# Masked attention: softmax sums inverted and scaled by quarters, two copies and one subtraction moved; the first rotary chunk in another order

## The chip, the core and the metric

The kernel runs on one core of one Trainium2 chip. The metric is the device time of one execution in microseconds (us). Three runs of the kernel before gave 1503.94, 1508.62 and 1511.71 us, median 1508.62 us.

A core has five instruction queues that run on their own and meet only at semaphores: TensorE (PE, with PEld for its weight loads), VectorE (DVE), ScalarE (ACT), GpSimd (POOL) and SyncE (SP), which issues transfers.

## The reference

Four residual layers over 4096 rows (2 batches of 2048) of width 512:

```
x = x + rotary_cross_attention(layernorm(x), ctx)   # 16 heads of 64, 128 keys, tanh cap, causal
x = x + quantised_ffn(layernorm(x))                 # one scale over all of x
x = x + masked_cross_attention(layernorm(x), ctx)   # 16 heads of 32, 128 keys
x = x + routed_experts(x)                           # expert by argmax of a softmax
```

The change touches the first and the third. The third computes for each row and head

```
scores = jnp.einsum('bhqd,bhkd->bhqk', Q, K) / math.sqrt(DV)
scores = jnp.where(mask, jnp.asarray(1e-09, scores.dtype), scores)
attn = jax.nn.softmax(scores, axis=-1)
ctx = jnp.einsum('bhqk,bhkd->bhqd', attn, V)
return ctx @ Wo.T + bo
```

## The kernel before

Each layer is a stage with a block per engine. The order on each engine is the order in which its block was written; nothing is scheduled later.

**Masked stage** (`masked_and_expert_stage`). It works on 32 tiles of 128 rows. `plan(n)` names the uses of four PSUM banks (`bank`) in the order in which TensorE fills them; use number u takes bank u modulo 4 and waits until the engine that reads use u-4 has freed it. The scores of one tile, 16 heads by 128 keys, have four more banks of their own (`score_ps`), single: the next tile's `scores` wait for all of this tile's exponentials.

A tile's softmax goes by quarters h = 0 to 3 of four heads. VectorE puts 1e-9 where the mask says (L1997) and takes the negated row maxima (L2003), for quarters 0 and 1 apart and for 2 and 3 in one piece of twice the length; the pair is `find_tops`. ScalarE exponentiates each head and adds up its row (`exponentials`, L1858). VectorE inverts the sums (`invert`, L2013), GpSimd scales the probabilities (`scale`, L1808), TensorE turns them (`turn_probs`, L2224: PT0 to PT3) and ScalarE copies them out of the bank (`turned_probs`, L1852). Then TensorE weighs the values (`weigh`, W); ScalarE and VectorE split the result into a high part (`attn_high`, L1865) and a low part (`attn_low`, L2023), and `output` (O) multiplies the parts by the output weights.

Beside that every step prepares a later tile: VectorE normalises its rows (`norm_stats` L1970 to L1975, `norm_row` L1982), with the power -0.5 on GpSimd between them (`deviation`, L1795); TensorE turns them (T), ScalarE and VectorE split them (`x_high` L1844, `x_low` L1988), TensorE projects the queries of the next pair of tiles (Qa, Qb, `project` L2153 to L2155), and ScalarE copies those out (`queries`, L1848). VectorE adds a finished output to its rows (`add_out`, L2019) and takes their statistics (`row_stats`, L2029).

The step order before: TensorE does Qa, PT2 and PT3 of the tile before, Qb, O, T, PT0 and PT1, W, next scores. ScalarE does exponentials 0, Qa, exponentials 1, PT2 and PT3, Qb, exponentials 2 and 3, the high rows, the high attention, PT0 and PT1. In the last chunk T comes earlier in the step.

**Rotary stage**. It works on 16 chunks of 256 rows, each with four units of four heads. TensorE projects a unit (`project`, L430) into one of two banks; VectorE rotates it in five instructions (`rotate_begin` L821 and L822, `rotate_end` L826, L827, L836) of which the first two free the bank. Scores, `exponentials` (a tanh pass L742 and an exponential pass L744), a causal mask on VectorE for the first chunk of each batch (L848), sums of the heads (`sums`, L1089) and values (`values`) follow. When all four units are summed, VectorE inverts the sums in five instructions (L973 to L981); `spread` (L1103) spreads the inverses over the heads' columns, into banks that the next chunk's first two projections held before. The inverses and the rotation share the buffer `swapped`. The first chunk (`first`) has an order of its own.

## Time and profile before

| | us |
|---|---|
| median of three runs | 1508.62 |
| profiled execution | 1507.56 |
| its span, first to last instruction | 1505.8 |
| TensorE busy | 1436.9 (95%) |
| VectorE busy | 1195.9 (79%) |
| ScalarE busy | 883.0 (59%) |
| GpSimd busy | 507.5 (34%) |

The span is what the trace shows; 1.8 us of the execution lie outside it. The rotary stage runs to about 610 us, the quantised layer to about 880 us, the masked one to about 1256 us, the experts to the end. Matmuls are pipelined and their ends are modelled: short ones start about 0.11 us apart and are shown 0.27 us long, so TensorE's busy time overstates what it needs. On the other engines an instruction that depends on nothing before it can start up to 0.1 us before its neighbour's shown end. "Busy" shares over the whole span mix stages, so the stretches of the two stages are looked at by themselves.

### The profile page before, as it was taken

How to read it: one execution, taken by the hardware profiler on the slowest of the kernel's cores; microseconds unless marked ns; L12 is line 12 of the kernel's file. 1: busy time of each engine (PE TensorE's matmuls, PEld its weight loads, DVE VectorE, ACT ScalarE, POOL GpSimd, SP SyncE). 2: the span in 40 equal slices, each digit the busy share in tenths (PEclk: the TensorE clock that was granted, in tenths of full speed). 3: DMA queues.
4: the chain of work that ended last, by engine and by line, in shares of the span. 5: the costliest groups of instructions: out<-in, count | busy, mean ns of one | idle time of the engine just before them, and what ended most of it. 6: DMA issues, size and time to landing. Idle time of an engine off the chain costs nothing. (4 is left out here: it accounts for less than half of the span.)

```text
span 1505.8 us, 30244 instructions
## 1 busy us (share of the span) xinstructions
PE 1436.9 (95%) x10610; PEld 1077.7 (72%) x10634; DVE 1195.9 (79%) x2517; ACT 883.0 (59%) x2090; POOL 507.5 (34%) x474
## 2 busy tenths in 40 slices
PE   7899999999999999899998998999999999998996
PEld 5677777777777777644443467888888877776885
DVE  6678787887887666688879977888888897786775
ACT  2444444444444443765568746889898887763342
POOL 0122222222222221200003744555555654764333
PEclk9999999999999999999999999999999999999998
DMA  8511111110111101132206610000000025225641
GB/s 295 184 47 45 45 45 45 46 41 8 44 36 36 45 8 77 46 154 125 107 1 251 273 41 3 3 2 2 3 4 3 3 75 204 103 99 185 204 148 57
DMA packets 47809, 118.36 MB, mean 79 GB/s; under 512 B 9422, under 2 KB 15950, under 8 KB 46032
## 3 DMA queue, kind: packets, MB, share of 16 engines
q1 hardware_dynamic: 42016, 100.03, 18.8%
q0 software_dynamic: 5680, 16.85, 2.9%
q8 instruction: 67, 1.10, 0.3%
q14 instruction: 46, 0.38, 0.1%
HBM read 78.90 MB, written 39.80 MB: 79 GB/s over the span
## 5 line engine op out<-in xcount | busy, mean ns | idle before, releaser
L1858 ACT ACTIVATE c_probs<-c_score,c_minus_top 128x128 f32<-128x128 f32 x512 | 180.3, 372 | 39.0 <-DVE c_minus_top L2003 34.4
L1808 POOL TENSOR_TENSOR c_probs<-c_probs,c_recip 128x512 f32<-128x512 f32 (+1 forms) x96 | 126.1, 1328 | 154.5 <-DVE c_recip L2013 154.5
L700 POOL TENSOR_TENSOR a_attn_lo_parts<-a_attn,a_attn_hi_parts 128x512 fp32r<-128x512 f32 x64 | 80.6, 1293 | 201.5 <-ACT a_attn_hi_parts L762 201.5
L758 ACT COPY a_attn<-a_pv_ps 128x512 f32<-128x512 f32 x64 | 36.6, 572 | 148.7 <-PE a_pv_ps L1064 148.7
L1478 POOL TENSOR_TENSOR xres<-xres,b_delta 128x512 f32<-128x512 f32 x24 | 48.3, 2027 | 208.9 <-DVE b_delta L1535 208.9
L1858 ACT ACTIVATION_READ_ACCUMULATOR c_probs<-c_score,c_minus_top 128x1 f32 x512 | 107.8, 210 | 0.0
L430 PE MATMUL a_bank<-a_x_hi_parts,a_wq_hi 128*128 128x256 f32 x512 | 106.8, 290 | 0.3 <-PEq L445 0.3
L696 POOL TENSOR_TENSOR a_x_lo_parts<-a_x_full,a_x_hi_parts 128x512 fp32r<-128x512 f32 x30 | 38.0, 1290 | 195.4 <-ACT a_x_hi_parts L733 195.4
L430 PE MATMUL a_bank<-a_x_lo_parts,a_wq_hi 128*128 128x256 f32 x512 | 103.2, 283 | 0.0
L430 PE MATMUL a_bank<-a_x_hi_parts,a_wq_lo 128*128 128x256 f32 x512 | 103.0, 283 | 0.0
L1032 PE MATMUL a_bank<-a_wo_hi,a_attn_hi_parts 128*128 128x512 f32 x248 | 99.4, 401 | 0.0
L727 ACT ACTIVATE a_x_full<-a_bank,a_shift,a_gain 128x256 f32<-128x256 f32 x60 | 30.2, 555 | 116.9 <-PE a_bank L422 116.9
L1034 PE MATMUL a_bank<-a_wo_hi,a_attn_lo_parts 128*128 128x512 f32 x248 | 98.1, 396 | 0.0
L1033 PE MATMUL a_bank<-a_wo_lo,a_attn_hi_parts 128*128 128x512 f32 x248 | 98.0, 395 | 0.0
L2540 ACT CAST d_xT_hi<-c_score 128x512 fp32r<-128x512 f32 x67 | 39.3, 587 | 99.2 <-PE c_score L2783 89.1
L1997 DVE COPY_PREDICATED_SCALAR c_score<-c_masks,c_tiny 128x512 f32 (+1 forms) x96 | 89.1, 928 | 5.5 <-issue 4.2
L1306 ACT ACTIVATE b_silu<-b_gate,ahead_scale 128x512 f32<-128x512 f32 x88 | 60.2, 684 | 56.6 <-PE b_gate L1400 55.9
L742 ACT ACTIVATE a_probs<-a_score_ps 128x1024 f32<-128x1024 f32 x64 | 65.6, 1026 | 44.2 <-PE a_score_ps L1049 44.2
L1400 PE MATMUL b_gate<-b_xT,ahead_gateT 128*128 128x512 bf16 x339 | 87.4, 379 | 3.2 <-ACT b_xT L1283 2.7
L1341 DVE SCALAR_TENSOR_TENSOR b_hidden<-b_up,ahead_scale,b_silu 128x512 f32<-128x512 f32 x88 | 65.8, 747 | 30.7 <-PE b_up L1400 27.4
L1400 PE MATMUL b_up<-b_xT,ahead_upT 128*128 128x512 bf16 x340 | 88.9, 379 | 0.4
L430 PEld LDWEIGHTS a_bank<-a_x_hi_parts,a_wq_hi 128*128 128x128 f32 x512 | 78.9, 190 | 13.7 <-issue 6.3
(358 smaller groups left out, 4306.6 us busy)
## 6 DMA issues: line engine op xcount, KB each, us to landing
hidden<-b_hidden SPq DMA_DIRECT2D x5, 2816.0 KB, 8.1
b_hidden<-hidden SPq DMA_DIRECT2D x5, 2816.0 KB, 11.9
xres<-in_x SPq DMA_DIRECT2D x8, 1024.0 KB, 14.3
d_we<-in_we SPq DMA_DIRECT2D x8, 1024.0 KB, 6.6
xres<-in_w_gate_up SPq DMA_DIRECT2D x7, 1024.0 KB, 5.4
d_got<-rows SPq DMA_DIRECT2D x20, 258.0 KB, 2.8
xres<-rows SPq DMA_DIRECT2D x19, 258.0 KB, 2.9
a_rot<-in_rot SPq DMA_DIRECT2D x16, 256.0 KB, 3.1
```

Of the source, the lines that this page charges most:

```text
L430: last = nc.tensor.matmul(out[:, i, :], w[:, k, cols], x[:, k, :], start=(j == 0 and i == 0), stop=(j == len(products) - 1 and i == 1))
L700: nc.gpsimd.tensor_tensor(of_spread(attn_lo, g), of_spread(attn, g), of_spread(attn_hi, g), ALU.subtract).then_inc(attn_lo_ready, 1)
L742: nc.scalar.activation(buf, score_ps[:, p % 2], ACT.Tanh, scale=1.0 / (DH0 ** 0.5 * GROK)).then_inc(capped, 1)
L1032: nc.tensor.matmul(out, hi, w_hi, start=first, stop=False)
L1033: nc.tensor.matmul(out, hi, w_lo, start=False, stop=False)
L1034: return nc.tensor.matmul(out, lo, w_hi, start=False, stop=last)
L1306: nc.scalar.activation(silu[:, u % RING, :], gate_ps[:, u % RING, :], ACT.Silu, scale=gate_scale[:, i:i + 1]).then_inc(silu_ready, 1)
L1341: nc.vector.scalar_tensor_tensor(hidden[:, n % KEPT, i, :], up_ps[:, u % RING, :], up_scale[:, i:i + 1], silu[:, u % RING, :], ALU.mult, A ...
L1400: last = nc.tensor.matmul(ps[:, u % RING, :], w[:, k, i * P:(i + 1) * P], xT[:, n % 2, k, :], start=(k == 0), stop=(k == KB - 1))
L1808: nc.gpsimd.tensor_tensor(part, part, recip[:, t % 2, heads].unsqueeze(2).to_broadcast([P, SCALED[half], KEYS]), ALU.mult).then_inc(scaled, 1)
L1858: last = nc.scalar.activation(probs[:, t, at, :], score_ps[:, h, g, :], ACT.Exp, bias=minus_top[:, h, g:g + 1], accum_out=total[:, t, at:a ...
L1997: ch.step(nc.vector.copy_predicated(part, masks[:, j, t, :].unsqueeze(1).to_broadcast(shape), tiny[:].unsqueeze(2).to_broadcast(shape)))
```

## The change

In the masked stage the unit of four steps becomes the quarter. ScalarE signals after every quarter's exponentials instead of every second; VectorE inverts the sums of four heads at a time, four times a tile; GpSimd scales four heads at a time, each piece after its own inverse. In the second half of the tile the two inverses stand behind `add_out` and behind `row_stats`. TensorE turns quarters 2 and 3 of the tile before (PT2, PT3) directly behind the scores, ahead of Qa, each with a wait for its own scaled piece; the banks are dealt in that order; ScalarE copies them ahead of its first exponentials. VectorE takes the low part of the attention (`attn_low`) at the end of the step, behind `x_low`, instead of between the first two maxima of the next.

In the first rotary chunk the next chunk's rows are turned ahead of the scores of unit 2; ScalarE copies and splits them ahead of the exponentials of unit 2; TensorE projects the next chunk's unit 0 ahead of the sums of units 2 and 3, and VectorE rotates it ahead of inverting the sums, with a wait because of the shared buffer. The other 15 chunks keep their order.

```diff
@@ -765,13 +765,10 @@
                     if "Q2" in s:
                         exponentials(n, b, 1)
                         raw(0)
-                    if first:
-                        exponentials(n, b, 2)
                     if "X0" in s:
                         x_turned(n + 1, 0, use("X0").full, use("X0").out)
                     if "Q2" in s and not first:
                         exponentials(n, b, 2)
-                    if "Q2" in s and not first:
                         raw(1)
                         exponentials(n, b, 3)
@@ -779,6 +776,7 @@
                         x_high(0, use("X0").emptied[1])
                         x_high(1, use("X1").emptied[1])
                     if first:
+                        exponentials(n, b, 2)
                         raw(1)
                         exponentials(n, b, 3)
...
@@ -968,6 +966,11 @@
                         mask(n, 3)
                     if "O0" in s:
                         add_out(1)
+                    if first:
+                        dve.wait_ge(ld_rot, 16 * (n + 1))
+                        rotate_begin(*queries(0, n + 1))
+                        rotate_end(n + 1, 0, use("Q0").emptied[1])
+                        dve.wait_ge(q_ready, (n + 1) * UNITS + 1)
...
                     if "X0" in s:
-                        dve.wait_ge(ld_rot, 16 * (n + 1))
-                        for g in range(2):
+                        if not first:
+                            dve.wait_ge(ld_rot, 16 * (n + 1))
+                        for g in range(1 if first else 0, 2):
                             rotate_begin(*queries(g, n + 1))
                             rotate_end(n + 1, g, use(f"Q{g}").emptied[1])
...
                         project(begin("Q3"), 3)
                     if first:
                         sums(0)
-                        scores(n, b, 2)
...
                         turn_x(begin("X0"), 0, xn)
                     if first:
                         turn_x(begin("X1"), 1, xn)
+                        scores(n, b, 2)
                         sums(1)
                         scores(n, b, 3)
                     elif "Q2" in s:
@@ -1165,20 +1169,21 @@
                         scores(n, b, 3)
                     if "Q2" in s:
                         values(n, b, 1)
-                    if first:
-                        sums(2)
                     if "X0" in s and not first:
                         turn_x(begin("X1"), 1, xn)
                     if "O0" in s:
                         output(1)
-                    if "Q2" in s and not first:
+                    if first:
+                        pe.wait_ge(x_lo_ready, 2 * (n + 2))
+                        project(begin("Q0"), 0)
+                    if "Q2" in s:
                         sums(2)
-                    if "Q2" in s:
                         sums(3)
+                    if "X0" in s and not first:
+                        pe.wait_ge(x_lo_ready, 2 * (n + 2))
+                        project(begin("Q0"), 0)
                     if "X0" in s:
-                        pe.wait_ge(x_lo_ready, 2 * (n + 2))
-                        for g in range(2):
-                            project(begin(f"Q{g}"), g)
+                        project(begin("Q1"), 1)
...
-                order = ("Qa", "PT2", "PT3", "Qb", "O", "T", "PT0", "PT1", "W") if left(n) else ("T", "PT2", "PT3", "O", "L", "PT0", "PT1", "W")
+                order = ("PT2", "PT3", "Qa", "Qb", "O", "T", "PT0", "PT1", "W") if left(n) else ("T", "PT2", "PT3", "O", "L", "PT0", "PT1", "W")
...
-                def scale(tile, t, half):
-                    pool.wait_ge(recip_ready, 2 * tile + half + 1)
-                    for at in range(half * HALF, (half + 1) * HALF, SCALED[half]):
-                        heads = slice(at, at + SCALED[half])
-                        part = probs[:, t % 2, heads, :]
-                        nc.gpsimd.tensor_tensor(part, part, recip[:, t % 2, heads].unsqueeze(2).to_broadcast([P, SCALED[half], KEYS]),
-                                                ALU.mult).then_inc(scaled, 1)
+                def scale(tile, t, h):
+                    pool.wait_ge(recip_ready, 4 * tile + h + 1)
+                    heads = slice(QUADS * h, QUADS * h + QUADS)
+                    part = probs[:, t % 2, heads, :]
+                    nc.gpsimd.tensor_tensor(part, part, recip[:, t % 2, heads].unsqueeze(2).to_broadcast([P, QUADS, KEYS]),
+                                            ALU.mult).then_inc(scaled, 1)
...
+                        first = isinstance(n, int) and tile == 0
                         if t < NT:
                             scale(tile, t, 0)
-                        first = isinstance(n, int) and tile == 0
+                            scale(tile, t, 1)
                         if first:
                             add_bias(2 * NT)
-                            scale(tile, t, 1)
+                            scale(tile, t, 2)
+                            scale(tile, t, 3)
...
                         if t < NT and not first:
-                            scale(tile, t, 1)
+                            scale(tile, t, 2)
+                            scale(tile, t, 3)
...
-                    if h % 2:
-                        last.then_inc(exped, 1)
+                    last.then_inc(exped, 1)
...
+                        if "PT2" in s:
+                            for h in (2, 3):
+                                turned_probs(here(f"PT{h}").full, here(f"PT{h}").out, t - 1, h)
                         if t < NT and not second:
                             exponentials(tile, t, 0)
...
-                        if "PT2" in s:
-                            for h in (2, 3):
-                                turned_probs(here(f"PT{h}").full, here(f"PT{h}").out, t - 1, h)
...
-                def invert(tile, t, half):
-                    heads = slice(half * HALF, (half + 1) * HALF)
-                    dve.wait_ge(exped, 2 * tile + half + 1)
+                def invert(tile, t, h):
+                    heads = slice(QUADS * h, QUADS * h + QUADS)
+                    dve.wait_ge(exped, 4 * tile + h + 1)
...
                             find_tops(tile, j, t, 0)
-                            attn_low(use(n, j, t - 1, "W"), tile - 2)
                             find_tops(tile, j, t, 1)
                             if not left(n):
                                 x_low(tile + 2 * NT, j, t, use(n, j, t, "T").out)
-                            mask_scores(tile, j, t, 2)
                             invert(tile, t, 0)
-                            take_tops(2)
+                            find_tops(tile, j, t, 2)
+                            invert(tile, t, 1)
                         if s["N"]:
                             norm_stats(tile + 2 * NT + 1, (t + 1) % 2)
                         if "O" in s:
                             add_out(use(n, j, t, "O"), tile - 2)
+                        invert(tile, t, 2)
                         if s["N"]:
                             norm_row(tile + 2 * NT + 1, (t + 1) % 2)
                         if "O" in s:
                             row_stats(use(n, j, t, "O"), tile - 2)
-                        invert(tile, t, 1)
+                        invert(tile, t, 3)
                         if left(n):
                             x_low(tile + 2 * NT, j, t, use(n, j, t, "T").out)
+                        if "W" in s:
+                            attn_low(use(n, j, t, "W"), tile - 1)
...
+                        if "T" in s and not left(n):
+                            turn_x(tile + 2 * NT, t, begin(here("T")))
+                        if isinstance(n, int) and n == LAST and t == NT:
+                            pe.wait_ge(exped, 4 * TILES - 2)
+                            gate(2, score_bank[0]).then_inc(experts.out_full, 1)
+                        if "PT2" in s:
+                            for h in (2, 3):
+                                pe.wait_ge(scaled, 4 * (tile - 1) + h + 1)
+                                turn_probs(here(f"PT{h}"), t - 1, h)
                         if "Qa" in s:
                             if t == 0:
                                 pe.wait_ge(freed["dve"], use(n, j, -1, "T").emptied[1])
                             project(begin(here("Qa")), 1 - j, 2 * t)
-                        if "T" in s and not left(n):
-                            turn_x(tile + 2 * NT, t, begin(here("T")))
-                        if isinstance(n, int) and n == LAST and t == NT:
-                            pe.wait_ge(exped, 2 * TILES - 1)
-                            gate(2, score_bank[0]).then_inc(experts.out_full, 1)
-                        if "PT2" in s:
-                            pe.wait_ge(scaled, SCALES * tile)
-                            for h in (2, 3):
-                                turn_probs(here(f"PT{h}"), t - 1, h)
...
                             for h in (0, 1):
-                                pe.wait_ge(scaled, SCALES * tile + h + 1)
+                                pe.wait_ge(scaled, 4 * tile + h + 1)
```

Line numbers move by up to seven from before to after. VectorE in a masked tile, from the low rows to the last maxima, before:

```order
L1988 TENSOR_TENSOR c_x_lo_parts<-c_bank,c_x_hi_parts 128x4x128
L1996 MEMSET c_held 128x1
L1997 COPY_PREDICATED c_score<-c_masks,c_tiny 128x512
L2003 TENSOR_REDUCE c_minus_top<-c_score 128x4
L2023 TENSOR_TENSOR c_attn_lo_parts<-c_bank,c_attn_hi_parts 128x512
L1996 MEMSET c_held 128x1
L1997 COPY_PREDICATED c_score<-c_masks,c_tiny 128x512
L2003 TENSOR_REDUCE c_minus_top<-c_score 128x4
L1996 MEMSET c_held 128x1
L1997 COPY_PREDICATED c_score<-c_masks,c_tiny 128x1024
L2013 RECIPROCAL c_recip<-c_total 128x8
L2003 TENSOR_REDUCE c_minus_top<-c_score 128x8
```

and with the change:

```order
L1991 TENSOR_TENSOR c_x_lo_parts<-c_bank,c_x_hi_parts 128x4x128
L2026 TENSOR_TENSOR c_attn_lo_parts<-c_bank,c_attn_hi_parts 128x512
L1999 MEMSET c_held 128x1
L2000 COPY_PREDICATED c_score<-c_masks,c_tiny 128x512
L2006 TENSOR_REDUCE c_minus_top<-c_score 128x4
L1999 MEMSET c_held 128x1
L2000 COPY_PREDICATED c_score<-c_masks,c_tiny 128x512
L2006 TENSOR_REDUCE c_minus_top<-c_score 128x4
L2016 RECIPROCAL c_recip<-c_total 128x4
L1999 MEMSET c_held 128x1
L2000 COPY_PREDICATED c_score<-c_masks,c_tiny 128x1024
L2006 TENSOR_REDUCE c_minus_top<-c_score 128x8
```

`c_attn_lo_parts` has moved ahead of the first mask, and the first inverse ahead of the third mask. The inverses are of four sums (128x4) instead of eight.

VectorE in the second half of a masked tile, from the last maxima to the next low rows, before:

```order
L2003 TENSOR_REDUCE c_minus_top<-c_score 128x8
L1970 BN_STATS c_stats<-xres 128x6
L1972 MEMSET c_held 128x1
L1973 BN_AGGR c_mv<-c_stats 128x2
L1975 TENSOR_SCALAR c_var<-c_mv 128x1
L2019 TENSOR_TENSOR xres<-c_bank,xres 128x512
L1982 TENSOR_SCALAR c_xn<-xres,c_mv,c_rstd 128x512
L2029 BN_STATS seen_stats<-xres 128x6
```

and with the change:

```order
L2006 TENSOR_REDUCE c_minus_top<-c_score 128x8
L2016 RECIPROCAL c_recip<-c_total 128x4
L1973 BN_STATS c_stats<-xres 128x6
L1975 MEMSET c_held 128x1
L1976 BN_AGGR c_mv<-c_stats 128x2
L1978 TENSOR_SCALAR c_var<-c_mv 128x1
L2022 TENSOR_TENSOR xres<-c_bank,xres 128x512
L2016 RECIPROCAL c_recip<-c_total 128x4
L1985 TENSOR_SCALAR c_xn<-xres,c_mv,c_rstd 128x512
L2032 BN_STATS seen_stats<-xres 128x6
L2016 RECIPROCAL c_recip<-c_total 128x4
```

Three inverses stand where one (the next row) stood; the second of the three is directly ahead of the normalised rows, `c_xn`.

VectorE in the first rotary chunk, from the causal masks on, before:

```order
L848 TENSOR_TENSOR a_probs<-a_probs,a_causal 128x4x128 x3
L973 RECIPROCAL a_swapped<-a_sum_ps 128x256
L975 CAST a_recip<-a_swapped 128x256
L977 SCALAR_TENSOR_TENSOR a_swapped<-a_recip,a_pick,a_swapped 128x256
L979 CAST a_recip<-a_swapped 128x256
L981 SCALAR_TENSOR_TENSOR a_recip<-a_recip,a_pick,a_swapped 128x256
L821 TENSOR_TENSOR a_q<-a_bank,a_rot 128x512
L822 TENSOR_TENSOR a_by_sine<-a_bank,a_rot 128x512
```

and with the change:

```order
L846 TENSOR_TENSOR a_probs<-a_probs,a_causal 128x4x128 x3
L819 TENSOR_TENSOR a_q<-a_bank,a_rot 128x512
L820 TENSOR_TENSOR a_by_sine<-a_bank,a_rot 128x512
L824 MEMSET a_held 128x1
L825 STREAM_SHUFFLE a_swapped<-a_by_sine 128x512
L834 TENSOR_TENSOR a_q<-a_q,a_swapped 128x512
L976 RECIPROCAL a_swapped<-a_sum_ps 128x256
L978 CAST a_recip<-a_swapped 128x256
L980 SCALAR_TENSOR_TENSOR a_swapped<-a_recip,a_pick,a_swapped 128x256
L982 CAST a_recip<-a_swapped 128x256
L984 SCALAR_TENSOR_TENSOR a_recip<-a_recip,a_pick,a_swapped 128x256
```

The five instructions that rotate the next chunk's unit 0 now stand ahead of the five that invert the sums.

## Rows read from the trace of the kernel before

**Rows 1.** Stretches: PE, PEld, DVE, ACT, POOL busy (count), granted clock, DMA.

```profile
948.00:1225.50 277.50, 271.45 (x3121) 236.25 (x3121) 247.68 (x544) 248.06 (x1040) 151.05 (x132) 1.00 0.03 8
70.60:74.00 3.40, 3.40 (x18) 3.40 (x17) 2.41 (x5) 0.00 (x0) 0.00 (x0) 0.50 0.00 0
```

**Rows 2.** Waits in 950 to 1225 us: total us, times, longest.

```profile
ACT c_probs L1858 <- DVE c_minus_top L2003: 25.3, 26, 1.1
...
PEld c_score L2177 <- ACT c_probs L1858: 5.8, 17, 0.4
```

**Rows 3.** ScalarE in one masked tile: start, length, line, op, tiles, idle before.

```profile
1078.41 0.37 ACT L1858 ACTIVATE c_probs<-c_score,c_minus_top 128x128 f32<-128x128 f32 x1 [1.06 <-DVE c_minus_top L2003]
...
1079.80 0.48 ACT L1848 ACTIVATE c_q<-c_bank,c_q_bias 128x256 f32<-128x256 f32 x1
...
1081.80 1.08 ACT L1852 COPY c_probsT<-c_bank 128x512 f32<-128x512 f32 x2
...
1082.74 0.52 ACT L1848 ACTIVATE c_q<-c_bank,c_q_bias 128x256 f32<-128x256 f32 x1
...
1083.27 0.37 ACT L1858 ACTIVATE c_probs<-c_score,c_minus_top 128x128 f32<-128x128 f32 x1
...
1086.03 0.62 ACT L1844 CAST c_x_hi_parts<-c_bank 128x512 fp32r<-128x512 f32 x1
```

**Rows 4.** VectorE in the same tile.

```profile
1075.92 0.69 DVE L1988 TENSOR_TENSOR c_x_lo_parts<-c_bank,c_x_hi_parts 128x512 fp32r<-128x512 f32 x1 [0.27 <-ACT c_x_hi_parts L1844]
...
1076.90 0.75 DVE L1997 COPY_PREDICATED_SCALAR c_score<-c_masks,c_tiny 128x512 f32 x1
...
1077.69 0.69 DVE L2003 TENSOR_REDUCE c_minus_top<-c_score 128x4 f32<-128x512 f32 x1
...
1078.30 0.68 DVE L2023 TENSOR_TENSOR c_attn_lo_parts<-c_bank,c_attn_hi_parts 128x512 fp32r<-128x512 f32 x1
...
1080.30 1.28 DVE L1997 COPY_PREDICATED_SCALAR c_score<-c_masks,c_tiny 128x1024 f32 x1
...
1081.95 0.20 DVE L2013 RECIPROCAL c_recip<-c_total 128x8 f32<-128x8 f32 x1 [0.36 <-ACT c_probs L1858]
...
1082.07 1.17 DVE L2003 TENSOR_REDUCE c_minus_top<-c_score 128x8 f32<-128x1024 f32 x1
...
1084.17 0.69 DVE L2019 TENSOR_TENSOR xres<-c_bank,xres 128x512 f32<-128x512 f32 x1
...
1084.91 0.55 DVE L1982 TENSOR_SCALAR c_xn<-xres,c_mv,c_rstd 128x512 f32<-128x512 f32 x1
```

**Rows 5.** GpSimd in the same tile.

```profile
1082.23 2.04 POOL L1808 TENSOR_TENSOR c_probs<-c_probs,c_recip 128x512 f32<-128x512 f32 x2 [3.36 <-DVE c_recip L2013]
...
1084.33 0.55 POOL L1795 TENSOR_TENSOR c_rstd<-c_var,c_minus_half 128x1 f32<-128x1 f32 x1
```

**Rows 6.** GpSimd and VectorE at the start of the masked stage.

```profile
892.50 1.29 POOL L1801 TENSOR_TENSOR xres<-xres,masked_bo 128x512 f32<-128x512 f32 x1
...
892.57 1.50 DVE L1982 TENSOR_SCALAR c_xn<-xres,c_mv,c_rstd 128x512 f32<-128x512 f32 x1 [0.67 <-POOL c_rstd L1795]
```

**Rows 7.** First rotary chunk, engine by engine: the same columns.

```profile
60.57 1.02 ACT L742 ACTIVATE a_probs<-a_score_ps 128x1024 f32<-128x1024 f32 x1 [3.00 <-PE a_score_ps L1049]
...
65.18 2.49 POOL L696 TENSOR_TENSOR a_x_lo_parts<-a_x_full,a_x_hi_parts 128x512 fp32r<-128x512 f32 x2 [7.62 <-ACT a_x_hi_parts L733]
...
68.99 0.64 PE L1089 MATMUL a_sum_ps<-a_probs,a_sum_to 128*32 128x256 f32 x8 [3.25 <-DVE a_probs L848]
...
69.70 1.76 DVE L973 RECIPROCAL a_swapped<-a_sum_ps 128x256 f32<-128x256 f32 x1 [0.76 <-PE a_sum_ps L1089]
...
72.67 0.48 DVE L981 SCALAR_TENSOR_TENSOR a_recip<-a_recip,a_pick,a_swapped 128x256 bf16<-128x256 bf16 x1
...
74.27 0.69 DVE L821 TENSOR_TENSOR a_q<-a_bank,a_rot 128x512 f32<-128x512 f32 x1 [1.12 <-PE a_bank L430]
...
79.08 0.61 PE L1103 MATMUL a_bank<-a_recip,a_pick_heads 128*128 128x256 bf16 x4
```

More of the change, by code:

```diff
@@ L1739, in masked_and_expert_stage @@
         total, recip = sb("total", [P, 2, H1]), sb("recip", [P, 2, H1])
-        HALF = H1 // 2
-        SCALED = [QUADS, HALF]
-        SCALES = sum(HALF // width for width in SCALED)
         LAST = NC - 1
@@ L2062, in first_step @@
                     invert(0, 0, 0)
+                    invert(0, 0, 1)
                     norm_row(2 * NT, 0)
@@ L2066, in first_step @@
                     add_values(1)
-                    invert(0, 0, 1)
+                    invert(0, 0, 2)
+                    invert(0, 0, 3)
                     for i in range(TOPS):
@@ L2071, in first_step @@
                     invert(1, 1, 0)
+                    invert(1, 1, 1)
                     x_low(2 * NT, 0, 0, use(0, 0, 0, "T").out)
@@ L2097, in body @@
                             find_tops(tile, j, t, 0)
-                            attn_low(use(n, j, t - 1, "W"), tile - 2)
                             find_tops(tile, j, t, 1)
@@ L2171, in scores @@
                     if not (isinstance(tile, int) and tile == 0):
-                        pe.wait_ge(exped, 2 * tile)
+                        pe.wait_ge(exped, 4 * tile)
                     at = slice(t * P, (t + 1) * P)
@@ L2295, in body @@
                         if isinstance(n, int) and n == LAST and t == NT:
-                            pe.wait_ge(exped, 2 * TILES)
+                            pe.wait_ge(exped, 4 * TILES)
                             gate_turn(TPC)
```

## The prediction

> **What bounds the kernel now.** I read the busy shares by stretch first, then the waits of the masked stage, then one masked tile engine by engine, then the first rotary chunk.
>
> The stretch from 948.0 to 1225.5 us holds 26 masked tiles: 277.50 / 26 = 10.67 us a tile [rows 1]. No engine is full in it by need: VectorE and ScalarE are each busy 9.5 us a tile, GpSimd 5.8, TensorE 10.4 by modelled ends and its weight loads 9.1. The waits say why: once a tile ScalarE stands still for the first maxima, 25.3 us in 26 waits, while TensorE, in 17 tiles, waits for ScalarE's last exponentials before the next scores [rows 2]. So a tile is a loop: scores, mask, maxima, exponentials, next scores. ScalarE idles 1.06 us at its start and then works without a break from 1078.41 to 1086.03, copies of PT2 and PT3 (0.94 us up to the next start) included [rows 3]. VectorE meanwhile spends 0.6 us on the attention's low part between two maxima, and waits 0.36 us with its first inverse for the second quarter's exponentials, although the third maxima, for which exponentials 2 wait, stand behind that inverse [rows 4].
>
> In the first rotary chunk TensorE has nothing to do for 3.25 us ahead of the last sums [rows 7], and soon after runs from 70.6 to 74.0 us at the lower of its two clock levels, 1.2 GHz (granted 0.50) [rows 1]. Beyond that chunk it does not wait in this stage, so what it gains there stays gained.
>
> **The change part by part.** The masked tile first. Take as zero the start of ScalarE's copy of the high rows (L1844), the first thing behind the last exponentials. The new loop goes along VectorE:
>
> 1. copy 0.62 [rows 3] and a hop of 0.03: low rows start at 0.65;
> 2. low rows, then attention's low part: two instructions that depend on nothing new start 0.61 apart (maxima 1077.69 to 1078.30 [rows 4]), so the first mask starts at 0.65 + 1.22 = 1.87;
> 3. mask to maxima 0.79, maxima to exponentials 0 0.72 (1077.69 [rows 4] to 1078.41 [rows 3]): 3.38;
> 4. exponentials 0 last 1.39 (to 1079.80), the signal 0.15 (1081.80 [rows 3] to 1081.95 [rows 4]): inverse 0 at 4.92;
> 5. inverse to the next instruction 0.12, long mask 1.28 and 0.04, long maxima 1.17 and 0.03 [rows 4]: exponentials 2 at 7.56;
> 6. exponentials 2 and 3, 1083.27 to 1086.03, 2.76 [rows 3]: 10.32.
>
> A tile thus takes 10.32 instead of 10.67: 0.35 less, and over 26 tiles 9.1 us. The five tiles outside the stretch, with other orders and other work on VectorE, I take at nothing, each within 0.35 us of it: 1.8 us either way.
>
> What stands beside the loop. ScalarE: its own way to exponentials 2 is 3.38 + 1.39 + 0.5 (queries) + 1.39 + 0.53 = 7.2, 0.4 us ahead of 7.56. The copies of PT2 and PT3 go into the idle 1.06 us, which the later first mask even lengthens by 0.24: 0.94 us of them costs nothing while those two turns come in time. They do: the last signal is at 0.15, inverse 3 at 0.18 to 0.38, GpSimd 0.08 later, half of 2.04 for four heads [rows 5], so PT3's piece is ready at 1.5, and the old first mask, which waited for the scores, began 1.63 after this copy: TensorE is through the scores only then, and PT2 still comes first. If that cover went, TensorE would stand still behind the scores with both projections, the output and the next scores queued behind it. The two more inverses are 0.12 us each of VectorE, in time in which it waits anyway (0.27 us for the high rows [rows 4]); inverse 1 sits behind the long maxima, inverse 2 and 3 behind sums that are ready. GpSimd's scaling grows from 2.04 + 1.90 to 4 times 1.02: nothing on an engine that is idle for 45% of the tile. The four-bank deal: PT2 now takes the bank that the low rows free at 0.65 + 0.69 = 1.34, before the scores end; the rest is freed earlier than it is asked for.
>
> TensorE needs at most its busy 271.45 / 26 = 10.44 us a tile and at least its weight loads' 9.09 [rows 1]. Ends being modelled, each of the five or so waits in a tile hides 0.1 us and more in that 10.44; I take 10.1, below the loop. At 10.44 the gain would be 0.23 a tile, 6.0 us.
>
> One place has hardly any margin: the normalised rows (L1982). Count from the start of the long maxima. Before, `add_out` starts 2.10 later [rows 4]; inverse 1 makes it 2.22, inverse 2 follows at 2.83, ends at 3.03, and GpSimd's third piece starts 0.08 later, at 3.11. The normalised rows wait for GpSimd's power: inverse 1 at 1.09 to 1.29, second piece 1.37 to 2.39, power 0.06 later and 0.55 long [rows 5], a hop of 0.03, so they start at 3.03. The two begin 0.08 us apart, and that they disturb each other the trace shows once: where GpSimd had begun 0.07 us earlier, this instruction took 1.50 us instead of 0.55 [rows 6, 4]. In the order now computed VectorE is first and GpSimd gives way, for which it has room. The Trainium skill has the rule in "SBUF — State Buffer", section "SBUF: two separate sides": VectorE and GpSimd share a port pair under an exclusive lock, and whichever starts first keeps it for its whole instruction while the other stops. The 1.50 us agree; by that rule the 0.08 us decide between the forecast and the first rival below.
>
> Now the rotary chunk. The exponentials of unit 2 (a pass of 1.02 from 60.57 and one a little longer, 2.1 us) go behind the copies of the next rows, so the low parts end 2.1 us earlier, at 65.18 + 2.49 - 2.1 = 65.6 [rows 7]. TensorE projects unit 0 from there to 68.6, in the old hole, and the sums of units 2 and 3 follow at about the old time; unit 1 comes next instead of second next. But VectorE is late next: it rotates first, four instructions of 0.7 like that at 74.27, 2.9 us from 68.7 on; then the inverses, 69.70 to 72.67 + 0.48, 3.45 long, to 75.1; then two more of the rotation free the second bank at 76.4. Only then can the spreading start, which was at 79.08 [rows 7]: 2.7 us earlier. Bounds: 3.25 and half of the 3.4 us at the low clock [rows 1], together 5.0, if VectorE cost nothing; 1.0 if TensorE's new wait ahead of the spreading, some 1.8 us, brings the low clock back; nothing if VectorE's longer chain eats it all. I take 2.7, the one worked out from rows.
>
> Sum, on the profiled execution of 1507.56 (span 1505.8 and 1.8 outside): 1507.56 - 9.1 - 2.7 = 1495.8. The median of the runs lies 1.06 above that execution, so 1497.
>
> **The rivals.**
>
> *The normalised rows lose the port.* If GpSimd's third piece is first, they end 0.95 us later (1.50 against 0.55 [rows 6, 4]). Behind them VectorE has the statistics, inverse 3, low rows, attention's low part and the next mask. Ready for the low rows it would be at 3.03 + 0.47 + 0.61 + 0.12 = 4.23, and they start at 1.20 + 2.76 + 0.65 = 4.61, so 0.38 is absorbed and the loop grows by 0.57 to 10.89: 0.22 more than before, 5.7 us over 26 tiles. With the rotary gain 1507.56 + 5.7 - 2.7 = 1510.6, as a median 1511.6: slower. It ends there from a hold of 0.83 us on (0.38 + 0.35 + 2.7 / 26). For it: 0.08 us of margin. Against: by count VectorE is first, and each tile repeats the same count.
>
> *TensorE is the bound.* 10.44 a tile: 1507.56 - 6.0 - 2.7 = 1498.9, as a median 1500. For it: the granted clock is full (1.00) and the busy row nearly so [rows 1]. Against: that busy time is modelled.
>
> *The rotary part gives nothing.* VectorE or the clock gives the 2.7 back: 1498.5, as a median 1499.5. For it: its chain there grows by a rotation. Against: the spreading waits for the second projection, which comes earlier.
>
> *The loop does not shorten.* Some other order, say the low part of the attention waiting for its high part, keeps the tile at 10.6: 1507.56 - 1.8 - 2.7 = 1503.1, as a median 1504. Against: ScalarE's high attention ends before VectorE needs it.
>
> **How the numbers follow.** Forecast 55%, port lost 18%, TensorE 12%, rotary nothing 9%, loop unchanged 6%. The forecast alone lies in 1493 to 1501 (five outer tiles 1.8, rotary 1.0 to 5.0). The range reaches down to 1491, for a loop that TensorE lets run at 10.2, and up to 1509, which leaves out most of the port's case. Half a per cent, 7.5 us, is about what a measurement of this kernel can tell from no change: faster is below 1501, slower above 1516. Below 1501 lie the forecast and most of the TensorE and rotary cases: 0.67. Between lie the loop unchanged and most of the port's case: 0.25. Above: 0.08, if the port is lost and more follows.
>
> **What the new profile would show.** Scores 10.3 us apart. ScalarE: no idle time but before the first exponentials and a little before exponentials 2, both ended by the maxima. VectorE: low rows still waiting for the high rows; normalised rows 0.55 long, where 1.5 would be the first rival; GpSimd's third piece a few tenths over 1.02. TensorE: no wait at PT3. First chunk: no hole before the last sums, spreading near 76.4, and after it every start some 2.7 us earlier. What would make it wrong: normalised rows above 1 us in the steady tiles, TensorE waiting at PT3 for GpSimd, or scores without a wait for exponentials.

## The result and the profile after

The changed kernel takes 1500.74 us (median of 8 runs, 1498.43 to 1501.79) beside 1507.48 for the kernel before (8 runs, 1503.94 to 1511.71): a ratio of 0.9957, 95% interval 0.9944 to 0.9969, or 6.7 us less. The forecast was 1497, with 1491 to 1509 as its range. The profiled execution has a span of 1498.9 us, 6.9 less than before's 1505.8. These 6.9 us are a sum of larger pieces, by the starts of the same instructions in the two traces. Not all of them come from the change: TensorE's lower clock (1.2 GHz, granted 0.50) falls into other places in the two executions.

| from | to | before | after | difference |
|---|---|---|---|---|
| 0 | first spreading of the rotary stage | 79.08 | 76.09 | -3.0 |
| there | first masked scores | 816.26 | 819.10 | +2.8 |
| first masked scores | scores of the fifth tile (4 steps) | 52.56 | 48.85 | -3.7 |
| there | scores of the 31st tile (26 steps) | 277.60 | 270.73 | -6.9 |
| there | scores of the last tile (1 step) | 12.09 | 12.07 | 0.0 |
| scores of the last tile | first turned rows of the experts | 19.10 | 24.15 | +5.1 |
| there | end of the span | 249.11 | 247.91 | -1.2 |

First the stretches of the changed kernel, in the columns of [rows 1]: the first rotary chunk up to its spreading, the 26 steps of the masked loop, and four short stretches in which TensorE had its lower clock: two ahead of the masked stage, one in its first tiles, one in the last tile.

```profile
59.00:76.10 17.10, 14.68 (x129) 10.20 (x122) 11.84 (x25) 9.96 (x14) 2.50 (x2) 1.00 0.06 16
944.00:1214.80 270.80, 267.39 (x3124) 235.06 (x3124) 251.48 (x597) 248.06 (x1041) 162.96 (x159) 1.00 0.03 8
793.90:800.70 6.80, 5.62 (x14) 2.04 (x15) 6.13 (x11) 6.80 (x5) 0.00 (x0) 0.50 0.00 0
879.20:882.60 3.40, 3.40 (x9) 2.69 (x10) 2.54 (x7) 1.56 (x1) 0.63 (x2) 0.50 1.00 364
906.50:909.90 3.40, 3.32 (x36) 2.59 (x38) 1.09 (x7) 1.17 (x2) 3.40 (x4) 0.50 0.00 0
1230.80:1234.20 3.40, 3.40 (x15) 3.21 (x16) 1.78 (x4) 1.32 (x3) 2.90 (x4) 0.50 0.52 202
```

270.73 / 26 = 10.41 us a tile where it was 10.67. The kernel before had, in its first masked tiles, three times the low clock of the changed one; the rotary part alone (e_rotary, below), whose masked stage is the old one, had as much as the changed kernel. First two stretches of before, then two of e_rotary:

```profile
906.90:913.70 6.80, 6.48 (x53) 5.79 (x52) 3.88 (x11) 1.48 (x3) 3.99 (x4) 0.50 0.01 2
941.00:944.40 3.40, 3.40 (x11) 2.73 (x10) 3.04 (x4) 3.37 (x14) 1.57 (x2) 0.50 0.00 0
...
907.00:910.30 3.30, 3.08 (x38) 2.41 (x36) 0.89 (x4) 1.17 (x2) 3.30 (x3) 0.50 0.00 0
941.00:944.40 3.40, 3.40 (x21) 2.67 (x19) 2.95 (x8) 3.38 (x15) 2.59 (x3) 1.00 0.00 0
```

e_rotary's first four steps take 50.30 us (895.54 to 945.84), between before's 52.56 and the changed kernel's 48.85. So of the 3.7 us some 2.3 go with the clock and some 1.4 with the change.

Back to the loop. The waits of that stretch (us in total, times, longest) answer to [rows 2].

```profile
ACT c_probs L1862 <- DVE c_minus_top L2006: 19.4, 39, 0.6
DVE c_x_lo_parts L1991 <- ACT c_x_hi_parts L1848: 7.7, 26, 0.3
DVE c_recip L2016 <- ACT c_probs L1862: 4.4, 26, 0.2
PEld c_score L2184 <- ACT c_probs L1862: 4.3, 17, 0.3
```

ScalarE waited once a tile for maxima before, 1.1 us at the longest; now it waits more often and shorter, 0.6 at most. One steady tile on VectorE, ScalarE and GpSimd, in the columns of [rows 3], answers to [rows 3 to 5]:

```profile
1078.28 0.62 ACT L1848 CAST c_x_hi_parts<-c_bank 128x512 fp32r<-128x512 f32 x1
...
1078.94 0.69 DVE L1991 TENSOR_TENSOR c_x_lo_parts<-c_bank,c_x_hi_parts 128x512 fp32r<-128x512 f32 x1 [0.30 <-ACT c_x_hi_parts L1848]
...
1080.15 0.75 DVE L2000 COPY_PREDICATED_SCALAR c_score<-c_masks,c_tiny 128x512 f32 x1
...
1081.66 0.37 ACT L1862 ACTIVATE c_probs<-c_score,c_minus_top 128x128 f32<-128x128 f32 x1
...
1083.20 0.18 DVE L2016 RECIPROCAL c_recip<-c_total 128x4 f32<-128x4 f32 x1 [0.17 <-ACT c_probs L1862]
1083.30 1.28 DVE L2000 COPY_PREDICATED_SCALAR c_score<-c_masks,c_tiny 128x1024 f32 x1
...
1085.88 0.37 ACT L1862 ACTIVATE c_probs<-c_score,c_minus_top 128x128 f32<-128x128 f32 x1 [0.59 <-DVE c_minus_top L2006]
...
1087.01 0.55 POOL L1797 TENSOR_TENSOR c_rstd<-c_var,c_minus_half 128x1 f32<-128x1 f32 x1
...
1087.59 0.55 DVE L1985 TENSOR_SCALAR c_xn<-xres,c_mv,c_rstd 128x512 f32<-128x512 f32 x1
1087.69 1.34 POOL L1809 TENSOR_TENSOR c_probs<-c_probs,c_recip 128x512 f32<-128x512 f32 x1
...
1088.63 0.62 ACT L1848 CAST c_x_hi_parts<-c_bank 128x512 fp32r<-128x512 f32 x1
```

Counted from 1078.28, the six steps of the forecast stand at 0.66, 1.87, 3.38, 4.92, 7.60 and 10.35; they were forecast at 0.65, 1.87, 3.38, 4.92, 7.56 and 10.32. The normalised rows start 0.10 ahead of GpSimd's third piece and keep their 0.55 us; the piece gives way and takes 1.34 instead of 1.04.

The rotary chunk, in the same columns, answers to [rows 7]:

```profile
68.15 1.09 PE L1093 MATMUL a_sum_ps<-a_probs,a_sum_to 128*32 128x256 f32 x16
...
74.66 0.68 DVE L819 TENSOR_TENSOR a_q<-a_bank,a_rot 128x512 f32<-128x512 f32 x1
...
76.09 0.60 PE L1107 MATMUL a_bank<-a_recip,a_pick_heads 128*128 128x256 bf16 x4 [1.73 <-DVE a_by_sine L820]
```

The hole ahead of the last sums is gone, a wait of 1.73 us for the rotation has come ahead of the spreading, and the clock stays up (1.00 to 76.10, where before it was 0.50 from 70.6 to 74.0).

What cost 5.1 us is the last tile. The same columns, the changed kernel from the last scores on:

```profile
1226.84 1.17 PE L2184 MATMUL c_score<-c_keys,c_q 32*128 32x128 f32 x32
...
1227.46 0.69 DVE L2026 TENSOR_TENSOR c_attn_lo_parts<-c_bank,c_attn_hi_parts 128x512 fp32r<-128x512 f32 x1 [0.47 <-ACT c_attn_hi_parts L1868]
1228.07 0.69 DVE L2620 CUSTOM_DVE_ANT_0 c_bank<-c_bank,router_bg 128x512 f32<-128x512 f32 x1
...
1229.85 0.69 ACT L2553 ACTIVATE masked_bv<-c_bank,d_minus_best 128x512 f32<-128x512 f32 x1 [1.44 <-DVE d_minus_best L2625]
...
1230.68 1.05 PE L2167 MATMUL c_bank<-ident,c_xn 128*128 128x128 f32 x4 [2.66 <-ACT masked_bv L2553]
...
1232.62 0.59 ACT L1856 COPY c_probsT<-c_bank 128x512 f32<-128x512 f32 x1 [1.99 <-PE c_bank L2231]
...
1233.95 0.37 ACT L1862 ACTIVATE c_probs<-c_score,c_minus_top 128x128 f32<-128x128 f32 x1
```

And the kernel before in the same place:

```profile
1237.53 0.70 DVE L2613 CUSTOM_DVE_ANT_0 c_bank<-c_bank,router_bg 128x512 f32<-128x512 f32 x1
...
1237.59 1.17 PE L2177 MATMUL c_score<-c_keys,c_q 32*128 32x128 f32 x32
...
1240.15 0.66 PE L2160 MATMUL c_bank<-ident,c_xn 128*128 128x128 f32 x4 [1.38 <-ACT masked_bv L2546]
...
1240.71 0.37 ACT L1858 ACTIVATE c_probs<-c_score,c_minus_top 128x128 f32<-128x128 f32 x1 [0.62 <-DVE c_minus_top L2003]
```

In the last two tiles VectorE also does a step of the router (`gate_top`), and TensorE's next turning needs the bank that ScalarE frees after that step. The moved low part of the attention now stands ahead of it and waits 0.47 us for its high part. The router's step starts 1.23 us after the scores instead of 0.06 ahead of them, TensorE's turning 3.84 after them instead of 2.56; TensorE stands idle for 2.66 us instead of 1.38, and the clock is low from 1230.80 on (the stretch above), so that the turning takes 1.05 us instead of 0.66. Exponentials 0 follow 7.11 us behind the scores instead of 3.12.

### The profile page after: what moved, and what is told of

It is laid out like the page before. It is cut to its first block and busy times, and to the rows that moved or that the text cites. A ratio compares the mean times of both kernels' runs of the same rounds, so it can differ in the third digit from the quotient of the medians.

```text
span 1498.9 us, 30421 instructions
## 1 busy us (share of the span) xinstructions
PE 1433.3 (96%) x10634; PEld 1074.0 (72%) x10634; DVE 1196.6 (80%) x2581; ACT 882.8 (59%) x2090; POOL 521.3 (35%) x506
## 5 line engine op out<-in xcount | busy, mean ns | idle before, releaser
L1809 POOL TENSOR_TENSOR c_probs<-c_probs,c_recip 128x512 f32<-128x512 f32 x128 | 141.1, 1106 | 135.8 <-DVE c_recip L2016 132.0
L1862 ACT ACTIVATION_READ_ACCUMULATOR c_probs<-c_score,c_minus_top 128x1 f32 x512 | 111.8, 218 | 0.0
```

Of the source, the lines that this page charges most:

```text
L1809: nc.gpsimd.tensor_tensor(part, part, recip[:, t % 2, heads].unsqueeze(2).to_broadcast([P, QUADS, KEYS]), ALU.mult).then_inc(scaled, 1)
L1862: last = nc.scalar.activation(probs[:, t, at, :], score_ps[:, h, g, :], ACT.Exp, bias=minus_top[:, h, g:g + 1], accum_out=total[:, t, at:a ...
```

## The experiments

**Half of the change each: e_masked and e_rotary.** The one keeps the first rotary chunk as it was, the other the masked stage.

> The masked part alone (quarters, turns, low part); the first rotary chunk as before. Theory (the two parts add up, and what the rotary part gave was taken back before the masked stage by TensorE's clock): first masked scores at 895.3 us as before, the loop 10.41 us a tile as after, the end of the stage as after; about 1507.5 - (10.75 - 5.0) = 1501.7 us, within 1 us of the changed kernel. Rival (the rotary part's 3 us are in the changed kernel's time somewhere): 1503.7 us.

Measured: 1503.49 us, ratio to before 0.9981 (0.9971 to 0.9990), 2.9 us less by the ratio; the rival's 1503.7 was right.

> The rotary part alone; masked tiles as before. Theory (the clock takes it back): the spreading near 76.1 us and all later starts 3.0 us earlier up to about 790 us, then low-clock stretches of TensorE at about 794 (longer than before) and 879 us, first masked scores at 895.2, and a time within 0.6 us of before. Rival (the gain stays, and the loss in the changed kernel belongs to the masked part or to chance): first masked scores at 892.3, 1504.5 us.

Measured: 1505.59 us, ratio 0.9989 (0.9979 to 1.0000), 1.7 us less by the ratio, with 2.7 forecast; the two medians lie only 0.7 apart (1505.59 and 1506.26), and the interval reaches to no gain. The two parts add up to 4.6, with 6.7 measured for both, which the intervals allow. Its trace looks as the theory has it: low stretches at 794.3 and 879.6 and the first masked scores at 895.54, where before had 895.34. Still the theory that the clock takes the rotary gain back falls. Here are the low-clock stretches of the masked part alone, where the program is the old one until the masked stage:

```profile
796.40:803.20 6.80, 5.73 (x14) 2.04 (x15) 6.13 (x12) 6.80 (x5) 0.00 (x0) 0.50 0.00 0
881.70:885.10 3.40, 3.40 (x9) 2.69 (x9) 2.61 (x7) 1.48 (x1) 0.56 (x2) 0.50 1.01 388
```

They are the changed kernel's, with no rotary change. The kernel before, profiled, had half of the first and not the second:

```profile
797.60:801.00 3.40, 2.61 (x7) 0.94 (x8) 2.92 (x6) 3.40 (x4) 0.00 (x0) 0.50 0.00 0
879.20:882.60 3.40, 2.77 (x16) 2.35 (x17) 2.45 (x10) 2.99 (x5) 0.66 (x4) 1.00 0.42 161
```

So nothing shows the +2.8 us ahead of the masked stage to be an effect of the change: one profiled execution of the old code had 6.8 us more of the lower clock there than another, and came from its spreading to the masked stage 2.95 us later (819.21 against 816.26). With equal stretches the rotary gain is kept: first masked scores at 895.54 with the rotary part alone, 897.60 with the masked part alone, 2.1 us apart, as their spreadings are (76.29 and 78.39). The other way round, e_best (below), whose program up to the masked stage is the changed kernel's, had before's short stretches, and its first masked scores come at 893.34, 2.0 ahead of before's.

**ScalarE's copies in the last tiles: e_last.**

```
-                        if "PT2" in s:
+                        if "PT2" in s and left(n):
...
                             queries(1 - j, 2 * t + 1, here("Qb").full, here("Qb").out)
+                        if "PT2" in s and not left(n):
+                            for h in (2, 3):
+                                turned_probs(here(f"PT{h}").full, here(f"PT{h}").out, t - 1, h)
```

> The changed kernel, but in the last two tiles (no queries to project) ScalarE's copies of the second half's turned tiles stand behind exponential 1 again, as in before. Theory (these copies hold exponential 0 of the last tile, since TensorE turns there only after the rows whose bank the router frees): exponential 0 starts about 3.1 us after that tile's scores instead of 7.1, everything behind it 4 us earlier, no low-clock stretch near 1231; 1496.7 us. Rival (VectorE's router step ahead of mask 0 sets that start): 1.3 us at most stay lost, gain under 2 us, 1499 us. Second rival (the experts wait for something else): 1500.7 us, no change.

Measured: 1500.75 us, ratio 0.9961 (0.9947 to 0.9975): no gain. Exponentials 0 start 4.4 us behind the scores, so the copies did hold them; but from the scores to the experts' first turned rows it still takes 23.15 us. The second rival was right: TensorE still starts its turning 3.84 us behind the scores, after 2.66 us of idle time. That this late turning sets the end is argued here; e_top tests it.

**The third mask: e_mask2.** The change had also put the third mask behind the first inversion, which waits for exponentials 0. Put back:

```
+                            mask_scores(tile, j, t, 2)
                             invert(tile, t, 0)
-                            find_tops(tile, j, t, 2)
+                            take_tops(2)
```

> The changed kernel with the third mask put ahead of the first inversion again, so it does not wait for exponential 0 nor stand behind the inversion. Theory (the loop of the changed kernel runs along VectorE from mask 0 to the third maxima): the wait of 0.17 and some 0.1 of the inversion leave the chain, 10.1 us a tile instead of 10.41, 26 x 0.25 = 6.5 us, 1494 us. Rival TensorE (every second tile its scores already start 0.5 behind exponential 3): the tiles go to 10.25 to 10.3 only, 1497 to 1499 us. Rival scaling: the first inversion is 1.1 us later, TensorE waits for the first scaled quarter, no gain or a loss, 1500.7 us or more.

Measured: 1493.01 us, ratio 0.9903 (0.9887 to 0.9919), 0.0054 below the changed kernel's ratio. The loop's 26 steps:

```profile
943.10:1207.10 264.00, 263.37 (x3124) 235.00 (x3124) 248.97 (x597) 250.75 (x1041) 161.44 (x160) 1.00 0.03 8
```

264.00 / 26 = 10.15, in the plain tiles (those in which VectorE does not also gather the router's statistics) 10.11 each. TensorE is busy through nearly all of it. Its weight loads' wait for exponentials ahead of the scores is nearly gone, 0.9 us in 3 tiles instead of 4.3 in 17: in the plain tiles the scores now start 0.45 us behind the end of the last exponentials, where they followed them by 0.05 to 0.15. So VectorE's chain bound the changed loop, and TensorE seems to bound this one, at 10.11, where the prediction took 10.1.

**The router's step first: e_top.** VectorE does `gate_top` ahead of the low part in the last two tiles:

```
+                        if isinstance(n, int) and n == LAST and t < NT:
+                            dve.wait_ge(bank_full, gate_use[t].full)
+                            gate_top(t)
                         if "W" in s:
                             attn_low(use(n, j, t, "W"), tile - 1)
...
-                        if isinstance(n, int) and n == LAST and t < NT:
-                            dve.wait_ge(bank_full, gate_use[t].full)
-                            gate_top(t)
```

> The changed kernel, but in the last two tiles VectorE does the router's step ahead of the low part instead of behind it. Theory (the low part, which waits for ScalarE's high part, holds the router's step, ScalarE's router exponentials, and with them the bank that TensorE's next turning needs, 1.3 us in each of the last two tiles, and TensorE's longer idle time there brings a low-clock stretch of 3.4 us, which costs 1.7): first turning of the last tile 2.6 us after its scores instead of 3.84, first expert rows about 19.8 us after the last scores instead of 24.15, 4.3 us off, 1496.4 us. Rival (the clock falls there all the same): 2.6 us off, 1498. Second rival (another wait sets the end of this stage, as it did when only the copies were put back): under 1 us off, 1500.

Measured: 1496.30 us, ratio 0.9934 (0.9922 to 0.9946), beside 0.9957 for the changed kernel.

```profile
1226.11 1.18 PE L2184 MATMUL c_score<-c_keys,c_q 32*128 32x128 f32 x32
...
1228.82 0.66 PE L2167 MATMUL c_bank<-ident,c_xn 128*128 128x128 f32 x4 [1.54 <-ACT masked_bv L2553]
```

The turning is 2.71 us behind the scores and takes 0.66 instead of 1.05; there is no low clock. From the scores to the first expert rows it takes 20.68 us instead of 24.15. The forecast's 4.3 us came out as 3.5 in the trace. The copies ahead of exponentials 0 still stand there (these start 4.80 behind the scores, 3.12 in before); that they hold the missing 0.8 is not shown by itself.

**The low part where it was: e_attn.** `attn_low` goes between maxima 0 and maxima 1 again.

> The changed kernel with the low part between maxima 0 and maxima 1 again, as in before, in all tiles. Theory (loop along VectorE; mask 0 starts with the scores instead of behind the low part, 0.57 earlier, but 0.69 comes between the maxima): 10.44 us a tile, 26 x 0.09 = 2.3 us more than 10.35 in the loop; the end of the stage 4.3 us shorter, since nothing stands ahead of the router's step: 1498.7 us. Rival (the place of the low part is what gave the gain): 10.67 a tile again, 1503 us.

Measured: 1495.75 us, ratio 0.9921 (0.9908 to 0.9934): undoing this piece is 0.36% faster than the change.

```profile
943.90:1213.30 269.40, 266.62 (x3120) 235.33 (x3121) 250.69 (x597) 248.85 (x1041) 162.64 (x159) 1.00 0.03 8
```

10.36 us a tile, 1.3 us less over the 26 than in the changed kernel: the low part's place gave the loop nothing, and cost the end 3.5 us (20.64 from the last scores to the experts).

**The turns where they were: e_turns, and the turns alone: e_halves.** The one puts turns and copies of the second half back and keeps the quarters; the other moves them in the kernel before, which inverts and scales in halves.

> The changed kernel with the second half's turns behind the first query projection on TensorE and ScalarE's copies of them behind exponential 1 again, as in before; quarters and low part as changed. Theory (ScalarE idles only 0.58 us ahead of exponential 2, and two copies take 1.1): exponential 2 some 0.5 us later, 10.85 us a tile, 1512 us. Rival (the turns' place doesn't matter, the quarters' inversions gave the gain): 10.35 to 10.45, 1501 to 1503 us.

Measured: 1511.17 us, ratio 1.0024 (1.0014 to 1.0035), slower than before. ScalarE waits for maxima ahead of exponentials 0, as in the kernel before and longer (1.7 us at most, 1.1 there); behind exponentials 1 the copies fill the time:

```profile
ACT c_probs L1862 <- DVE c_minus_top L2006: 36.3, 25, 1.7
```

280.08 / 26 = 10.77 us a tile.

> The kernel before, with only the second half's turns moved (TensorE: ahead of the first query projection; ScalarE: their copies ahead of exponential 0); inversions and scaling in halves as before. Theory (the quarters are what makes the move possible: GpSimd ends the second half's scaling at 1077.63, 0.8 us after the scores on TensorE, and the copies then hold exponential 0 by 0.6 to 0.9): 11.2 to 11.5 us a tile instead of 10.67, 1507 + 26 x 0.7 = 1525 us. Rival (TensorE and ScalarE have room for the wait): 10.67 or less a tile, 1507 us or less; then the quarters are not needed.

Measured: 1532.32 us, ratio 1.0162 (1.0131 to 1.0192); 11.49 us a tile (298.69 / 26).

```profile
ACT c_probsT L1852 <- PE c_bank L2224: 24.2, 23, 1.1
PE c_bank L2224 <- POOL c_probs L1808: 23.7, 23, 1.1
```

TensorE waits 1 us a tile for the half that GpSimd scales, and ScalarE behind it. Quarters with the low part but without the turns cost 0.1 us a tile, turns alone 0.8, both together gain 0.3: here the quarters are worth something only with the turns early. e_turns still has the third mask behind the inversion, though, which costs the changed kernel 0.26 a tile; quarters with the old turns and the old place of the third mask were not run.

**The port: e_poolfirst.** Inversion 2 ahead of the added output, so that GpSimd's third piece is under way when the rows start:

```
+                        invert(tile, t, 2)
                         if "O" in s:
                             add_out(use(n, j, t, "O"), tile - 2)
-                        invert(tile, t, 2)
```

> The changed kernel with the inversion of quarter 2 ahead of the addition of the output, so GpSimd's third piece runs beside that addition and is under way when the normalised rows start. VectorE then also waits some 0.65 us for exponential 2. Rival A of the prediction (a GpSimd piece that is under way holds the rows, 1.5 us instead of 0.55): rows near 1.5 us, 1.55 us more a tile, 26 x 1.55 = 40 us, 1541 us. Against it (the rows keep 0.55): 0.6 us more a tile, 1516 us.

Measured: 1511.77 us, ratio 1.0025 (1.0011 to 1.0039); 10.73 us a tile (279.05 / 26), of which the first, 11.35, begins inside a stretch of the lower clock (945.0 to 948.4). The plain tiles of the second half take 10.62.

```profile
1084.22 0.18 DVE L2016 RECIPROCAL c_recip<-c_total 128x4 f32<-128x4 f32 x1 [0.50 <-ACT c_probs L1862]
1084.32 0.68 DVE L2022 TENSOR_TENSOR xres<-c_bank,xres 128x512 f32<-128x512 f32 x1
...
1084.48 1.04 POOL L1809 TENSOR_TENSOR c_probs<-c_probs,c_recip 128x512 f32<-128x512 f32 x1
...
1084.91 0.89 DVE L1985 TENSOR_SCALAR c_xn<-xres,c_mv,c_rstd 128x512 f32<-128x512 f32 x1
```

Neither number: here the rows took 0.89. They came when 0.61 of the piece was left, and ended 0.28 behind it. In eight tiles less was left and they took 0.63 to 0.70, again ending 0.28 behind; the rows of [rows 6] do so too (1.50 long, 892.57 to 894.07, behind a piece that ends at 893.79). The addition, under way when the piece began, kept its 0.68. So the disturbance is real, and its price goes with what is left of GpSimd's piece. The plain tile grew by 0.27; how much of that is the rows' 0.34 and how much VectorE's wait of 0.50 for exponentials 2 is not separated.

**All three mended: e_best.**

> The changed kernel with the third mask ahead of the first inversion, the router's step ahead of the low part and the copies behind exponential 1 in the last two tiles. Theory (the loop at TensorE's bound of 10.11 us a tile, and the end as in before): 1493.0 - 4.3 - 0.7 = 1488 us. Rival (the end is set by TensorE alone, which the earlier steps don't shorten): 1491 us or more.

Measured: 1488.11 us, ratio 0.9868 (0.9853 to 0.9883): 1.3% below the kernel before, and below the changed kernel.

```profile
942.90:1206.80 263.90, 263.29 (x3120) 235.10 (x3120) 248.82 (x597) 250.23 (x1041) 161.26 (x159) 1.00 0.03 8
```

The last scores start at 1218.67, the experts' first turned rows at 1238.34: 19.67 us, nearly the 19.10 of before.

## Why the prediction was nearly right

*The loop along VectorE, 10.32 us a tile.* Right in each of its six steps, 10.35 measured in the tile shown, and from one copy of the high rows to the next in every plain tile of the loop. The term of 9.1 us is 6.9, though: the plain tiles went from 10.65 to 10.35, not from 10.67 to 10.32 (among the early ones of before are several of 10.6), and the four tiles in which VectorE also gathers the router's statistics gained only 0.05 each.

*"The five tiles outside the stretch ... I take at nothing, each within 0.35 us of it".* This is the step that failed, in the last tile. Its end lost 5.1 us, and that was looked for nowhere: the prediction followed `attn_low` through the tile that repeats, and not through the two in which the router's step stands behind it. That step could be read in the code: the moved call went ahead of `gate_top`, and the bank that TensorE turns into is freed through it. e_top, which gives back 3.5 of the 5.1, and e_attn show it; e_best, with all three parts mended, gives back 4.5. The first four steps gained some 1.4 by the change, within the 1.8 allowed for all five, but not each within 0.35: from the fourth scores to the fifth it is 12.82 in e_rotary and 11.62 in the changed kernel.

*The spreading at 76.4, 2.7 us.* Right, and so is the chain: the rotation starts at 68.46 (68.7 forecast) and TensorE waits for the second one's first half. It is 76.09, and the clock did not fall there: of the twelve traces the three with the old order have a low stretch at about 70 us, the nine with the new order none. In time the part alone measured 1.7 us (0 to 3.2).

*"What it gains there stays gained".* Right in the traces with equal low-clock stretches (2.1 us kept between e_masked and e_rotary, 2.0 between before and e_best), although before's and the changed kernel's alone seem to say the opposite.

*The rivals.* The port was not lost: VectorE was ahead by 0.10 us in the tile shown, with 0.08 forecast, and by 0.10 to 0.16 in all 26 tiles. The price of losing it would have been smaller than the 0.95 us taken, as the rows would have met a piece of 1.04 and not of 1.29 us [rows 6]; ending 0.28 behind it, as they did in e_poolfirst, they would have been at most 0.77 late, an estimate (1.04 + 0.28 - 0.55). The Trainium skill's rule ("SBUF — State Buffer", section "SBUF: two separate sides"), that the first to start keeps the pair for its whole instruction, agrees with the order in both cases seen here. "The 1.50 us agree" holds for the order alone: by a full stop the rows would have ended their own 0.55 behind the piece, and they ended 0.28 behind it. TensorE was not the bound at 10.44: the changed kernel's plain tiles take 10.35, and in e_mask2 TensorE runs a tile in 10.11. The loop did shorten.

*The sum.* 9.1 and 2.7 were forecast, 11.8 in all; in the traces these two terms gave 6.9 and 3.0, 1.9 short. What was taken at nothing has two sources. The change gained some 1.4 in the first tiles and lost 5.1 in the last one. The clock cost 2.8 ahead of the masked stage and gave back some 2.3 in its first tiles. The 1.2 in the last stage, where no code changed, are as large as the clock makes them: from the experts' first rows to the end the traces take 247.8 to 248.6 us with 3.4 us of low clock (the changed kernel) and 248.6 to 249.9 with 6.8 (before), and 247.2 with none (e_halves), the low clock at the very end left aside. So of the 6.9 us about 6.2 come from the change and 0.7 from the clock, by these differences. That a change worth 6.2 and not 11.8 came within the range was in part luck: the loss in the last tile took less than half of what the rest gained, and the range was wide enough for it. Of the 3.7 us by which the median missed 1497, 1.1 is the offset between before's median and its profiled execution, which eight runs don't show (1507.48 against 1507.56).

*Missed besides.* The change's own order put the third mask behind an inversion that waits; the prediction counted that wait (step 4) and did not ask what the old order of these two would give. It is worth 0.26 us a tile, by e_mask2.

## What to carry to other kernels

When a call is moved in a loop's body, follow it through the first and last rounds too, where other work stands next to it; there one instruction that waits 0.47 us held three engines. A chain of starts and durations along the engines in question, counted from one tile of the trace, forecast the plain tiles of a loop within 0.03 us, so it is also the tool for trying orders that the change doesn't offer. And before a loss or a gain between two profiles is put down to a change, look at whether the clock's low stretches alone explain it; a run that has the old code and the same stretches tells.

## What the hardware showed that was not expected

TensorE's low-clock stretches come and go between executions of the same instructions: 3.4 us of them ahead of the down projections in two profiles (before and e_best), 6.8 in the others, and one near 880 us in those others alone. 6.8 us more of the lower clock there moved the masked stage by 2.95 us (819.21 against 816.26). In the last tile they followed TensorE's idle time in all twelve traces: after an idle 2.66 to 2.78 us (the changed kernel, e_last, e_mask2, e_masked, e_turns, e_poolfirst) the clock was low for 3.4 us, after 1.38 to 1.54 (the other six) it stayed up. And VectorE and GpSimd disturbed each other in both directions, and each time the loser ended at a fixed distance: the normalised rows 0.28 us behind GpSimd's piece, whether that cost them 0.1 us or 0.95, and the piece 0.90 behind the rows (1.25 to 1.34 long instead of 1.04).
